# One block behind attention: the first 16 tiles routed in attention's drain, their full blocks computed ahead, the shared expert 512 wide

**Profile.** The page is one execution under the profiler, slowest core; times in us unless marked ns, Lnnn a source line. Parts: engine busy times, 40 slices in busy tenths (PEclk is TensorE's granted clock), DMA queues, the critical chain, the costliest instruction groups (busy, mean ns, idle before and its releaser), DMA issues. The chain is left out here.

```text
span 549.0 us, 14412 instructions
## 1 busy us (share of the span) xinstructions
PE 444.2 (81%) x5191; PEld 301.9 (55%) x5191; DVE 374.9 (68%) x857; ACT 308.0 (56%) x546; POOL 323.6 (59%) x433
## 2 busy tenths in 40 slices
PE   5999889999999998889994589944999999994000
PEld 2444445554555554435553479933999999993000
DVE  3568755887888789975511875522899898993095
ACT  1147856787878887665743557722454545451035
POOL 5412675657473766366687778840366666667185
PEclk9999976999999999985997989975999999998555
DMA  3233442635444552521111111109411111100353
GB/s 90 75 104 100 131 113 65 163 111 162 112 142 136 147 146 62 155 72 54 40 50 43 55 45 52 41 30 281 119 46 45 46 45 37 38 26 22 139 210 110
DMA packets 63127, 50.29 MB, mean 92 GB/s; under 512 B 7354, under 2 KB 54596, under 8 KB 63060
## 3 DMA queue, kind: packets, MB, share of 16 engines
q1 hardware_dynamic: 58516, 40.91, 26.5%
q0 software_dynamic: 4544, 8.47, 4.9%
HBM read 24.96 MB, written 22.95 MB: 87 GB/s over the span
## 5 line engine op out<-in xcount | busy, mean ns | idle before, releaser
L554 DVE TENSOR_REDUCE row_max<-s_ps 128x2 f32<-128x512 f32 x256 | 164.9, 683 | 55.3 <-PE s_ps L712 52.8
L413 ACT ACTIVATE probs<-ring_ps 128x1024 f32<-128x1024 f32 x128 | 130.8, 1023 | 62.8 <-PE ring_ps L730 62.7
L1653 POOL DMA_INDIRECT results<-gated,dest x78 | 78.7, 1009 | 64.2 <-DVE gated L1754 51.1
L1725 ACT ACTIVATE hid_r<-h_ps_r,bias 128x256 f32<-128x256 f32 x156 | 61.2, 475 | 73.9 <-PE h_ps_r L1390 73.9
L712 PE MATMUL s_ps<-qk_stack 24*128 24x256 f16 x512 | 88.7, 283 | 11.8 <-DVE row_max L554 6.9
L730 PE MATMUL ring_ps<-qk_stack 26*128 26x256 f16 x512 | 88.4, 283 | 0.0
L1357 POOL DMA_INDIRECT slots<-rows,slot_at x64 | 70.7, 1105 | 20.8 <-issue 18.1
L712 PEld LDWEIGHTS s_ps<-qk_stack 24*128 24x128 f16 x512 | 35.3, 95 | 70.9 <-issue 32.7
L748 PE MATMUL av_ps<-probs,v_aug 128*32 128x256 f32 x1024 | 73.5, 408 | 0.0
L1402 PE MATMUL y_ps_r<-w,hid_r 128*128 x312 | 58.2, 220 | 0.0
L1403 PE MATMUL y_ps_r<-w,hid_r 128*128 x312 | 57.9, 219 | 0.0
(11 more groups left out here) (208 smaller groups left out, 1046.4 us busy)
## 6 DMA issues: line engine op xcount, KB each, us to landing
qk_stack<-qk_rows SPq DMA_DIRECT2D x64, 96.0 KB
slots<-empty_row SPq DMA_DIRECT2D x13, 390.0 KB, 5.3
qk_rows<-qk_parts SPq DMA_DIRECT2D x16, 256.0 KB, 2.6
experts<-results SPq DMA_DIRECT2D x8, 512.0 KB, 6.9
rows_in<-slots SPq DMA_DIRECT2D x3, 1040.0 KB, 11.0
w_stage<-in_w_fc SPq DMA_DIRECT2D x9, 256.0 KB, 3.1
w_stage<-in_w_proj SPq DMA_DIRECT2D x9, 256.0 KB, 3.6
x_t<-in_x_t SPq DMA_DIRECT2D x16, 128.0 KB, 2.2
```

The lines of the kernel that those rows point to most:

```text
L413: nc.scalar.activation(probs[:, n % PROBS], ring(key), ACT.Exp, scale=SCORE_SCALE).then_inc(ring_emptied, 1)
L554: nc.vector.tensor_reduce(row_max[:, h], s1_ps[:, h % 2], AX_X, ALU.max, negate=True).then_inc(max_done, 1)
L1653: nc.gpsimd.indirect_dma_start(out=a["results"][:, :], out_offset=bass.IndirectOffsetOnAxis(ap=dest[:, t.buf, half:half + 1], axis=0), in_ ...
L1725: act_ = nc.scalar.activation(hid[:, t.buf % 2, cols], h_ps[:, t.buf % 2, cols], ACT.Gelu_apprx_tanh, scale=1.0 / UNIT, bias=bias[:, t.buf ...
```

**Starting point.**

| | us |
|---|---|
| median of 3 runs | 547.76 |
| lowest and highest run | 545.5, 553.11 |
| the profiled execution | 550.83 |
| its span, first to last instruction | 549.0 |
| mean granted TensorE clock | 0.901 |

**Reference program.**

```python
x = _layernorm(x + attention(x))                       # 4096 tokens x 128
shared = new_gelu(xf @ Wfc_s + bfc_s) @ Wproj_s + bproj_s        # hidden width 512
topk_p, topk_i = jax.lax.top_k(jax.nn.softmax(xf @ Wr), 2)
gate = topk_p / jnp.sum(topk_p, axis=-1, keepdims=True)          # put at the two experts
for e in range(8):
    h = new_gelu(xf @ Wfc[e] + bfc[e]) @ Wproj[e] + bproj[e]
    routed = routed + h * gate[:, e:e + 1]
x = _layernorm(x + shared + routed)
```

**Modification.** The last three blocks become one (share_route_and_normalise), with one order on each engine and no barrier inside. Six things differ:

- The weights come one place later: the triple of load, cast and split that stood in steps 2, 3 and 4 is gone, and one in steps 13, 14 and 15 is new.
- Share 0 is routed in steps 17 and 18 (ROUTE_STEP), no longer in 13 to 15, and in attention only 4 sends go out, in step 18.
- Share 0's slots are laid out in two parts. First come, expert by expert, the blocks that share 0 fills whole (`fill_whole`, `begin_parts`); there are at least 9 of them (FULL_BLOCKS). Then come the unfilled blocks, into which share 1 goes on.
- The shared expert takes four tiles at once: its first layer has 12 matmuls of 512 columns for a group, its bias goes into ScalarE's gelu.
- The 18 slot tiles of the 9 full blocks are loaded when share 0's 32 sends have landed; the other 60 when share 1's have. TensorE goes from the shared expert to block 0, and waits for the other slots ahead of the turn of block 9.
- In the routed blocks ScalarE multiplies by the gate (`weigh`), the biases are copied ahead, and eight buffers instead of four hold results. SP loads the results as soon as their sends have landed. The tail works in place.

```diff
-PICK_STEP, COUNT_STEP, PLACE_STEP = 13, 14, 15
+ROUTE_STEP = 17
-PLACED = {15: (0, 3), 16: (2, 3), 17: (2, 3), 18: (2, 2)}
+PLACED = {18: (0, 4)}
-CAST_AT = (3, 4, 5, 7, 9, 11, 12, 13, 15)
-SPLIT_AT = (4, 5, 6, 8, 10, 12, 13, 14, 16)
-LOAD_AT = (2, 3, 4, 6, 8, 10, 11, 12, 14)
+CAST_AT = (4, 5, 7, 9, 11, 12, 13, 14, 15)
+SPLIT_AT = (5, 6, 8, 10, 12, 13, 14, 15, 16)
+LOAD_AT = (3, 4, 6, 8, 10, 11, 12, 13, 14)
...
+FULL_BLOCKS = TOP * SHARES[0][1] // 2 - (EXPERTS - 1)
...
+    def fill_whole(self):
...
+        then(nc.vector.tensor_reduce(a["blocks"][:, 1], a["full"][:], AX_X, ALU.add))
+        then(nc.vector.tensor_tensor(whole, a["taken"][:, 1].unsqueeze(2).to_broadcast(EM),
+                                     a["block_start"][:, 1:MOST_BLOCKS].unsqueeze(1).to_broadcast(EM), ALU.is_ge))
+        then(nc.vector.tensor_reduce(a["blocks"][:, 0], whole, AX_X, ALU.add))
...
+            copy_rows(sp, a, LAST_GROUP)
+            sp.wait_ge(a["rows_placed"][0], 16 * TOP * SHARES[0][1])
+            load_slots(0, FIRST, first_loaded)
+            load_slots(FIRST, FULL, full_loaded)
+            sp.wait_ge(a["rows_placed"][1], 16 * TOP * (TOKEN_TILES - SHARES[0][1]))
+            for lo in range(FULL, SLOT_TILES, LOAD):
+                load_slots(lo, min(lo + LOAD, SLOT_TILES), rest_loaded)
+            for buf in range(RING):
+                sp.wait_ge(sent[buf], 32 * times_sent(buf, SLOT_BLOCKS))
+            for g in range(GROUPS):
+                load_results(g)
...
+                if n == FULL_BLOCKS:
+                    pe.wait_ge(rest_loaded, 16 * -(-(SLOT_TILES - FULL) // LOAD))
...
+            for n in range(SLOT_BLOCKS + PROJ_LAG):
+                if n % 4 == 0 and n < SLOT_BLOCKS:
+                    load_experts(n // 4)
+                if n < SLOT_BLOCKS:
+                    turn(n)
+                if 0 <= n - FC_LAG < SLOT_BLOCKS:
+                    fc(n - FC_LAG)
+                if 0 <= n - PROJ_LAG < SLOT_BLOCKS:
+                    proj(n - PROJ_LAG)
```

More of the change, by code:

```diff
@@ L637, in step @@
                 if now.exists():
[L638 to L642, removed]
-                    router.offset(0)
[L644 to L668, removed]
+                    for h in range(8, HEADS):
+                        largest(now, h)
+                if t == ROUTE_STEP:
+                    counts_taken(0)
+                    router.tally(0)
+                    router.fill_whole()
+                    router.begin_parts()
+                    router.claim(0)
+                    router.offset(0)
+                    router.rank(0)
+                if t == ROUTE_STEP + 1:
+                    router.place(0, 1)
+                    router.move_on(0)
             run_steps(step)
@@ L944 @@
 FAR_BELOW = -3.0e38
-class Tile:
-    def __init__(self, u, c, back, count):
-        self.n = u * 4 + (c - back)
-        self.buf = (c - back) % 4
-        self.count = count
-        self.fixed = isinstance(u, int)
-    def exists(self):
-        return not self.fixed or 0 <= self.n < self.count
-    def since(self, n):
-        return not self.fixed or self.n >= n
-def run_tiles(step, steps):
-    for s in range(steps):
-        step(s // 4, s % 4)
 def make_moe_buffers(nc, a, ctx):
@@ L1194, in split @@
         dve.wait_ge(a["routing_consts"], ROUTING_CONSTS)
-        for name in ("taken", "blocks", "shift", "end", "free"):
-            then(nc.vector.memset(a[name][:, 0], 0.0))
+        then(nc.vector.memset(a["taken"][:, 0], 0.0))
     def find(self, c, k):
@@ L1472, in proj @@
[L1472 to L1485 removed]
+            table = {}
@@ new lines, in load_experts, with turn @@
+            def load_experts(u):
+                of = slice(max(0, 4 * u - 4), max(0, 4 * u - 4) + 8)
+                _, values = nc.values_load_multi_w_load_instructions(
+                    expert_of[0:1, of], engines=[mybir.EngineType.PE], min_val=0, max_val=EXPERTS - 1,
+                    skip_runtime_bounds_check_because="the table is capped at the last expert")
+                table.update({of.start + k: value for k, value in enumerate(values)})
+            def turn(n):
+                if n == 0:
+                    pe.wait_ge(first_loaded, 16)
+                if n == FIRST // 2:
+                    pe.wait_ge(full_loaded, 16)
+                if n == FULL_BLOCKS:
+                    pe.wait_ge(rest_loaded, 16 * -(-(SLOT_TILES - FULL) // LOAD))
+                if n >= 2:
+                    pe.wait_ge(slots_taken, n - 1)
+                for half in range(2):
+                    for part in range(2):
+                        to = (2 * part + half) * P
+                        mm = nc.tensor.transpose(t16[:, n % 2, to:to + P], parts_in[:, 2 * n + half, part * D:(part + 1) * D],
+                                                 a["ident_h"][:])
+                mm.then_inc(slots_turned, 1)
@@ L1553, in make_table, with copy_biases @@
                 then(nc.vector.tensor_scalar(expert_f[:], expert_f[:], float(EXPERTS - 1), None, ALU.min))
-                then(nc.vector.tensor_copy(expert_of[:], expert_f[:]))
-            low(0)
-            low(1)
+                then(nc.vector.tensor_copy(expert_of[:], expert_f[:]), table_made)
+            def copy_biases(lo):
+                _, values = nc.values_load_multi_w_load_instructions(
+                    expert_of[0:1, lo:lo + 8], engines=[mybir.EngineType.DVE], min_val=0, max_val=EXPERTS - 1,
+                    skip_runtime_bounds_check_because="the table is capped at the last expert")
+                for n in range(lo, min(lo + 8, SLOT_BLOCKS)):
+                    nc.vector.tensor_copy(bias[:, n:n + 1], b_units[:, bass.ds(values[n - lo], 1)]).then_inc(biases_made, 1)
```

721 lines of the change are left out of this document (318 added, 403 removed).

**Outcome.** Run time went down by 5.3%.

The changed kernel takes 520.56 us (median of 10 runs, 519.9 to 522.23), the kernel before 551.28 beside it (10 runs, 545.5 to 554.04): a ratio of 0.947, 95% interval 0.943 to 0.950. The profiled execution of the changed kernel took 519.85 with a span of 518.1. Ratios and their intervals leave out runs that lie over 1.5% above the fastest of the same kernel, so they are not quite the quotients of the medians given. The runs of the kernel before spread far more than those of the changed kernel; where that comes from is the subject of the last experiment.

A forecast was written before the change was run, and what follows sets the result against it. No engine bounds all stages; one chain does: attention 278.1 + 2.4 + sends 86.2 + 2.0 + load 17.0 + 6.2 + blocks 85.1 + 12.8 + 2.0 + tail 33.7 = 525.5 us span, forecast 525, range 511 to 541.

The forecast's parts named there:

- Attention's steps: Steps 4 and 5 lose a TensorE stall and low clock, -7.45 us; steps 13 to 16 lose routing, -13.19.
- The drain: Attention's last steps, where routing now stands: 2.4, about 0.4 and 1.5 us more, sum +4.3, ends +2 and +7.
- Placing: Sends of rows after attention rise from 47 to 60 at 1.436 us each: 86.2 us, ends 75.6 and 96.6.
- What the early blocks cover: Before block 9: shared expert and nine early blocks (27.4 us) hide under the sends, so a cheaper shared expert saves nothing.
- TensorE idle 10 us or more: Ahead of block 9: TensorE stands idle that long before its turn, a sign that the prediction holds.
- The signs of being wrong: No TensorE idle stretch ahead of block 9, or sends under 1.3 or over 1.6 us on average.
- The load and the clock behind it: After the last row send: landing 2.0, load 17.0 us; then 6.2 to block 6's result, 2.5 of it for clock.
- GpSimd needs 2.58 us a block and keeps up: In the routed blocks: GpSimd sends a block's results in 2.58 us, while TensorE's blocks take 3.04.
- The second boundary goes too: Between the last result send and the load of results: landing 2.0 us in place of 8.11, without the program boundary.
- Tail 33.7 unchanged: From the load of results to the span's end: 33.7 us as before, with the same instructions in the same order.
- rival 3: Sends of rows run free, since VectorE has little to do after the nine blocks: -10.6 us, 514; chance 0.10.
- Rival 5: TensorE gets the first share too late, so no block is early: +27 us, 552; chance 0.03 with the unforeseen.

The follow-up runs named there:

- the last experiment: The kernel before, unchanged, run once more for a second profile: 542.26 us, a span of 540.5.
- The triple alone: The kernel before with only one weight's load, cast and split moved from steps 2, 3, 4 to 13, 14, 15: 542.55 against 546.32 us, ratio 0.995.
- The pause behind block 16: GpSimd's 8.5 us drain in the changed kernel with a load semaphore for each 20 tiles and a drain added behind block 16's results: 519.61 us.

**Why the prediction was right, and where it missed.**

- **Attention's steps**: right in mechanism, 3.7 us short. The gains were 8.84 and 13.82 for 7.45 and 13.19 (steps of 13.6 and 15.0 us alternate, and steps 4 and 5 are both short ones, where I took the average), and step 4 began 1.66 sooner in this pair of profiles, which I had at nothing. The triple alone shows the first, the step from it to the changed kernel the second. The 36.06 us that I read were one execution's: the same wait of 1.8 us cost 5 us less in the other profile. The median carried that spread into the forecast.
- **The drain**: +4.2 for +4.3, the parts less well: 1.7, 1.2 and 1.3 us from z to z to attention's end for 2.4, 0.4 and 1.5. A lump of routing there costs 4 us, in full attention 31.
- **Placing**: mis-sized, 79.32 for 86.2. "I keep 1.436, as the new stage has the same subtraction" was the step that failed: the pace depends on whether sends and subtraction fall into step, not on the subtraction's being there. Every profile of the old stage has 1.43 to 1.45 a send, every one of the new stage with the subtraction from SBUF 1.31 to 1.39 (the wait of 10.5 us left out).
- **What the early blocks cover**: wrong. "They would be done 95 us after the first send, ahead of the remaining slots at 105" became 96.4 and 98.5. I took the old stage's 67.6 us as a bound that the new shared expert would undercut; it took 70.4 (275.13 to 345.53), with TensorE waiting for the low halves once a group, 16.7 us in all. So "cost or save nothing" does not hold: no slack of 10 us was left on either side, as the runs with fewer sends and with an earlier shared expert show. Of what would show it, "TensorE idle 10 us or more" ahead of block 9 failed: it was idle for 2.14. The signs of being wrong were missed by little: an idle stretch there was, and the sends' 1.32 us is just above the 1.3 named.
- **The load and the clock behind it**: 19.23 and 6.18 for 19.0 and 6.2. The clock's share of the latter was 1.6, not 2.5.
- **"GpSimd needs 2.58 us a block and keeps up"**: wrong. Every other result is held, 2.98 a block; it kept pace only because TensorE takes as long. The pause behind block 16 shows it.
- **"The second boundary goes too" and "Tail 33.7 unchanged"**: missed by 4.5. The barrier's drain did not vanish; it moved to the program's end, where GpSimd has all 138 sends since attention to drain.
- **Rivals**: none came true in whole. Of rival 3's 10.6 us some two thirds came (6.9). Rival 5's price, 27, was twice the real one, 13.

As a span the total was 7.4 us too long, as a median 4.4; the errors partly cancel, -3.8, -1.0, -6.9 and -0.7 against +4.5. That the sum came so near is in part luck: it follows one chain with room beside it, where there were two of nearly one length.

The lock of the shared ports is described in the Trainium skill ("SBUF — State Buffer", section "SBUF: two separate sides") for VectorE instructions in a two-port mode or with two SBUF inputs; the prediction had left that condition out. The runs agree with it: all 22 sends inside a subtraction that reads PSUM were free, and with all halving read from PSUM so were all 78 results.

**What to carry to other kernels.**

Before calling an engine hidden, add up the other engine's whole road to the same point; two roads of 96 and 98 us leave no cover, whatever each gains. A barrier that is removed may leave its drain behind: look where the engine that issued the DMAs must drain next, and put a drain where that engine has slack. And a moved step's price is that of its form in its new place: the same routing cost 4 us in the drain and 31 in the middle.

**What the runs showed of the hardware.**

- GpSimd's drain at a block's end grows with the sends since the last one: counted from the end of its last work, 0.4 us after 4 sends, 1.5 after 17, 6.4 after 78 and 9.1 after 138; without sends 0.1.
- A send of rows that begins inside VectorE's subtraction or halving of values in SBUF lasts about 0.96 plus what is left of that instruction less 0.13 us (1.43 with 0.60 left); inside the subtraction that reads PSUM it takes 0.96. Not every instruction with its input in SBUF holds one: inside a reduction of 1x704 values with 0.76 us left (kernel before, 325.17) a send took 0.96.
- TENSOR_SCALAR of 128x1024 from f32 to f16 takes 696 ns from SBUF and 1225 from PSUM; the subtraction of the same size takes 1225 from either.
- Two executions of one program, with the same 1.8 us wait of TensorE, had a mean clock of 0.76 and 0.94 in the two steps around it.
